# Modulation of a retention block: gates as columns with one transpose, columns in short steps, a VectorE shift for the first sample, contiguous layouts, new orders

## The diff under test

The parts of wmod are stored one after the other, the scale of the first norm (CA) ahead. The scale columns of all samples come from TensorE, 8 instructions right after the load of that part. The shift (SA) of sample 0 comes from VectorE: a product of the transposed weights and a broadcast, activated row of c, and a sum along the row. The other parts, the gates among them, become columns on TensorE in five separate steps. The gates are worked on as 16 columns in 128 partitions; one transposition turns them to rows, which go to DRAM once and come back broadcast. For unit 0 the modulation and the qk product go in two halves by contraction chunk. The identity is loaded right behind the first rows of x. The inputs x, wmod and the qkvg weights and the output have layouts in DRAM in which each partition's part is contiguous. The dummy matmuls between transposition and qk go from 12 to 2, and 13 stand behind qk. All orders are new. Declarations, renamed weight tiles and most of the orders are left out below.

```diff
-SA, CA, GA, SB, CB, GB = range(6)
+CA, SA, GA, SB, CB, GB = range(6)
...
 ORDERS = {
     "SP": steps(
-        "0:rows 0:rows.1 0:rows.2 0:rows.3 1:qb 2:qb 3:qb 4:qb 5:qb 0:out 1:out 6:qb 7:qb 2:out 3:out 4:out 5:out "
-        "6:out 7:out"),
+        "0:rows 0:rows.1 1:qb 2:qb 3:qb 0:out 1:out 4:qb 5:qb 2:out 3:out 6:qb 7:qb 4:out 5:out 6:out 7:out"),
     "PE": steps(
-        "0:cols 0:ht 0:fill.12 0:qk 0:vg 0:qkt 0:vg.1 0:cols.1 1:ht 0:sc 0:rows 0:st 1:qk 0:o 0:o.1 1:vg 1:vg.1 "
-        "0:st.1 0:had 0:yt 1:qkt 2:ht 0:had.1 0:proj 0:had.2 2:vg 2:qk 1:st 0:had.3 0:h2t 2:vg.1 1:sc 2:qkt 0:up "
...
+        "0:cols 0:ht 0:fill.2 0:qk 0:fill.13 0:vg 0:qkt 0:cols.1 0:vg.1 0:cols.2 1:ht 0:cols.3 0:st 0:sc 0:cols.4 "
+        "0:cols.5 1:vg 0:o 0:o.1 0:rows 0:st.1 1:vg.1 1:qk 2:ht 0:yt 0:had 0:had.1 0:proj 1:qkt 2:vg 0:had.2 "
...
     "DVE": steps(
-        "0:stats 0:norm 0:cols 0:wqk 0:hlo 1:stats 0:rope 0:qb 1:norm 0:sc 0:sc.1 0:cols.1 1:hlo 2:stats 0:st "
-        "3:stats 0:ss 1:rope 0:ss.1 0:rows 2:norm 0:y 0:y.1 0:wo 0:st.1 0:ytlo 4:stats 0:w13 2:hlo 0:proj 0:w2 "
...
+        "0:stats 0:norm 0:mul 0:sum 0:cols 0:wqk 0:hlo 1:stats 0:rope 1:norm 0:qb 0:cols.1 1:hlo 2:stats 0:sc "
+        "0:sc.1 0:rows 3:stats 0:st 0:ss 2:norm 0:ss.1 0:wo 0:y 0:y.1 1:rope 0:ytlo 0:st.1 2:hlo 0:w2 0:proj "
...
     "ACT": steps(
-        "0:wqk 0:h 0:wvg 0:vg 0:qkt 0:qb 0:wo 0:kspl 0:vg.1 1:h 0:rows 0:w13 0:w13.1 0:ss 0:w13.2 0:ss.1 1:vg "
-        "1:vg.1 0:yt 2:h 1:kspl 1:qkt 0:w2 0:w2.1 0:w2.2 2:vg 0:h2 2:vg.1 2:kspl 0:up 1:ss 0:hid 0:w2.3 1:ss.1 "
...
+        "0:wqk 0:h 0:wvg 0:vg 0:wo 0:qb 0:w13 0:vg.1 0:kspl 0:qkt 1:h 1:vg 0:ss 0:ss.1 0:rows 1:vg.1 0:yt 2:h "
+        "0:w2 1:qkt 2:vg 0:w2.1 0:w2.2 1:kspl 0:h2 0:w13.1 0:w13.2 0:up 0:w13.3 0:w2.3 2:vg.1 2:qkt 2:kspl 1:ss "
...
     "POOL": steps(
-        "0:stats 0:wvg 1:stats 0:rope 0:w2r 0:w2r.1 2:stats 0:w2r.2 0:ss 0:ss.1 1:rope 0:w2r.3 3:stats 0:proj "
-        "2:rope 2:kspl 1:ss 1:ss.1 0:hid 1:proj 3:rope 0:hid.1 4:stats 2:st 0:hid.2 0:hid.3 2:ss 2:ss.1 5:stats "
...
+        "0:stats 0:wvg 1:stats 0:rope 0:w2r 0:w2r.1 2:stats 0:w2r.2 0:ss 0:ss.1 0:w2r.3 1:rope 3:stats 0:proj "
+        "2:rope 4:stats 2:kspl 1:ss 1:ss.1 0:hid 0:hid.1 2:st 1:proj 3:rope 3:kspl 0:hid.2 0:hid.3 2:ss 2:ss.1 "
...
+def adaln_block_kernel(nc, x, c_t, c_0, w_qk, w_vg, w_o, gnorm, w13, w2, wmod, wmod_cols, ident_in, consts, trig, gate_dram, out):
...
-        gate_row = xn2[0:B].rearrange("b g d -> b (g d)")
+        gate_row = xn2[0:GW, 0, 0:P]
...
             def load_x(u):
-                sp.dma_start(xres[:, u], x[u // 2, u % 2 * UT:(u % 2 + 1) * UT].rearrange("(t p) d -> p t d", p=P)
-                             ).then_inc(in_x0[u].sem, 16)
+                sp.dma_start(xres[:, u], x[:, u]).then_inc(in_x0[u].sem, 16)
 
             sp.dma_start(c_sb[:], c_t).then_inc(in_c.sem, 16)
             load_x(0)
-            for i in range(2):
-                sp.dma_start(wmod_sb[:, :, i * D:(i + 1) * D], wmod[:, :, i * D:(i + 1) * D]).then_inc(in_mod1[i].sem, 16)
             sp.dma_start(ident[:], ident_in).then_inc(in_id.sem, 16)
-            sp.dma_start(raw_qkvg[:, :, 0:QK], w_qkvg[:, :, 0:QK]).then_inc(in_wqk.sem, 16)
-            sp.dma_start(raw_qkvg[:, :, QK:QK + VG], w_qkvg[:, :, QK:QK + VG]).then_inc(in_wvg.sem, 16)
+            sp.dma_start(wmod_sb[:, CA], wmod[:, CA]).then_inc(in_ca.sem, 16)
+            sp.dma_start(c_row[:], c_0).then_inc(in_crow.sem, 16)
+            sp.dma_start(wmod_t[:], wmod_cols).then_inc(in_wt.sem, 16)
+            sp.dma_start(raw_qk[:], w_qk).then_inc(in_wqk.sem, 16)
+            sp.dma_start(raw_vg[:], w_vg).then_inc(in_wvg.sem, 16)
             sp.dma_start(trig_sb[:, 0], trig[:, 0]).then_inc(in_trig[0].sem, 16)
             load_x(1)
             sp.dma_start(raw_w2[:], w2).then_inc(in_w2.sem, 16)
             sp.dma_start(cst[:], consts).then_inc(in_cst.sem, 16)
             sp.dma_start(trig_sb[:, 1], trig[:, 1]).then_inc(in_trig[1].sem, 16)
-            sp.dma_start(wmod_sb[:, :, 2 * D:6 * D], wmod[:, :, 2 * D:6 * D]).then_inc(in_mod2.sem, 16)
+            sp.dma_start(wmod_sb[:, SA:], wmod[:, SA:]).then_inc(in_mod.sem, 16)
             sp.dma_start(gcol[:], gnorm).then_inc(in_gn.sem, 16)
             sp.dma_start(raw_wo[:], w_o).then_inc(in_wo.sem, 16)
             sp.dma_start(raw_13[:, 0], w13[0]).then_inc(in_w13[0].sem, 16)
-            sp.dma_start(xres[:, 2:UNITS], x[1:B].rearrange("b (t p) d -> p (b t) d", p=P)).then_inc(in_xr.sem, 16)
+            sp.dma_start(xres[:, 2:UNITS], x[:, 2:UNITS]).then_inc(in_xr.sem, 16)
             for i in range(1, PIECES):
                 sp.dma_start(raw_13[:, i], w13[i]).then_inc(in_w13[i].sem, 16)
...
+                elif kind == "rows" and k == 0:
+                    sp.wait_ge(a_rows.sem, 1)
+                    sp.dma_start(gate_dram.rearrange("b (q w) -> (b q) w", w=P), gate_row).then_inc(s_gates.sem, 16)
                 elif kind == "rows":
-                    spread = gate_dram.rearrange("b (q w) -> (b q) w", w=GW)
-                    if k == 0:
-                        sp.wait_ge(a_rows.sem, 1)
-                        sp.dma_start(gate_dram, gate_row).then_inc(s_gates.sem, 16)
-                    elif k == 1:
-                        sp.wait_ge(s_gates.sem, 16)
-                        sp.dma_start(gate, spread).then_inc(s_gates.sem, 16)
-                    elif k == 2:
-                        sp.wait_ge(d_rows.sem, 3)
-                        sp.dma_start(spread, gate).then_inc(s_gates.sem, 16)
-                    else:
-                        sp.wait_ge(s_gates.sem, 48)
-                        sp.dma_start(gates[:].rearrange("p b g d -> p (b g d)"), gate_dram.rearrange(
-                            "(o b) n -> o (b n)", o=1).to_broadcast([P, B * 2 * D])).then_inc(s_gates.sem, 16)
+                    sp.wait_ge(s_gates.sem, 16)
+                    sp.dma_start(gates[:].rearrange("p b g d -> p (b g d)"), gate_dram.rearrange(
+                        "(o b) n -> o (b n)", o=1).to_broadcast([P, B * 2 * D])).then_inc(s_gates.sem, 16)
...
-                    sp.dma_start(out[u // 2, par * UT:(par + 1) * UT].rearrange("(t p) d -> p t d", p=P),
-                                 xres[:, u]).then_inc(stored.sem, 16)
+                    sp.dma_start(out[:, u], xres[:, u]).then_inc(stored.sem, 16)
...
+            def columns(ps, parts, done):
+                for n, (part, h) in enumerate(itertools.product(parts, range(KC))):
+                    for kc in range(KC):
+                        mm = pe.matmul(ps[:, n * B:(n + 1) * B], wmod_sb[:, part, kc, h * P:(h + 1) * P], sc_sb[:, kc, :],
+                                       start=(kc == 0), stop=(kc == KC - 1))
+                mm.then_inc(done.sem, 1)
...
                 if kind == "fill":
                     keep_clock(k, False)
+                elif kind == "cols" and k == 0:
+                    pe.wait_ge(a_sc.sem, 1)
+                    pe.wait_ge(in_ca.sem, 16)
+                    columns(pu1, (CA,), t_ca)
...
+                    if k == 1:
+                        pe.wait_ge(in_mod.sem, 16)
+                        pe.wait_ge(d_ca.sem, 1)
+                    at = (pu1, k - 1) if k < 4 else (pacc[:, D:D + GW], k - 4)
+                    columns(at[0][:, at[1] * KC * B:(at[1] + 1) * KC * B], ((SA, SB, CB, GA, GB)[k - 1],), t_cols)
...
+                    pe.wait_ge(in_id.sem, 16)
+                    pe.wait_ge(d_rows.sem, 3)
+                    pe.transpose(pacc[0:GW, 0:P], gate, ident[:]).then_inc(t_rows.sem, 1)
...
+                    if u == 0:
+                        for kc in range(KC):
+                            pe.wait_ge(d_h0lo.sem, kc + 1)
+                            for j in range(2):
+                                of = slice(j * P, (j + 1) * P)
+                                mm = three(pb[:, j * QK:(j + 1) * QK], [((h1_hi[:, kc, of], h1_lo[:, kc, of]),
+                                                                         (wqk_hi[:, kc], wqk_lo[:, kc]))],
+                                           start=(kc == 0 and j == 0), stop=(kc == KC - 1))
+                        mm.then_inc(t_qk.sem, 1)
+                        return
...
+                elif kind == "mul":
+                    dve.wait_ge(a_crow.sem, 1)
+                    dve.wait_ge(in_wt.sem, 16)
+                    dve.tensor_tensor(prod[:], wmod_t[:], c_row[:].unsqueeze(1).to_broadcast([P, KC, D]), ALU.mult
+                                      ).then_inc(d_prod.sem, 1)
+                elif kind == "sum":
+                    dve.wait_ge(d_prod.sem, 1)
+                    dve.reduce_sum(mod_cols[:, 0, 0], prod[:], AX.X).then_inc(d_shift.sem, 1)
                 elif kind == "cols":
-                    dve.wait_ge(t_cols.sem, k + 1)
-                    for n, add in ((2 * k, 0.0), (2 * k + 1, 1.0)):
-                        ins = dve.tensor_scalar(mod_cols[:, :, n, :], pstate[:, n * KC * B:(n + 1) * KC * B].rearrange(
```

(163 more changed lines are left out.)

## The program it belongs to

```python
x = L0_attn_x                                     # (4, 512, 256) float32
mod = (silu(L0_c) @ L0_wmod).reshape(4, 6, 1, 256)
sa, ca, ga, sb, cb, gb = (mod[:, i] for i in range(6))
ga = (2 * (ga >= 0) - 1) * maximum(abs(ga), 0.25)  # gb the same
h = layernorm(x) * (1 + ca) + sa
x = x + ga * retention(h)      # q, k with rope; v, g; 4 heads; gated, normed; @ Wo.T
h = layernorm(x) * (1 + cb) + sb
x = x + gb * ffn(h)            # silu(h W1) * (h W3), Walsh-Hadamard, @ W2.T
```

## Baseline

| what | before |
|---|---|
| median of 3 runs | 259.67 us |
| the profiled execution | 258.86 us, span 256.8 us |
| TensorE busy | 246.6 us (96%), 1928 matmuls |
| VectorE, ScalarE, GpSimd busy | 163.5, 113.7, 134.4 us |
| TensorE busy from 28 to 34 us | 4.64 us |
| TensorE busy from 34 to 40 us | 6.00 us |
| TensorE busy from 40 to 200 us | all of it |
| TensorE busy from 250 to 257 us | 4.13 us |
| transfers | 13.77 MB, 1476 of 11614 packets under 512 bytes |

### Its profile

How to read it: one execution, slowest core, us unless ns; L and a number is a source line. 1 busy time by engine, 2 the same in 40 slices (tenths; PEclk the granted TensorE clock), 3 DMA queues, 4 the chain that set the end, 5 groups by cost and what they waited for, 6 DMA issues and landing times.

```text
span 256.8 us, 5045 instructions
## 1 busy us (share of the span) xinstructions
PE 246.6 (96%) x1928; PEld 232.7 (91%) x1928; DVE 163.5 (64%) x344; ACT 113.7 (44%) x233; POOL 134.4 (52%) x157
## 2 busy tenths in 40 slices
PE   7779899999999999999999999999999989999995
PEld 7666767999999999999999999999999979999995
DVE  3466789988767767458684785477356655544522
ACT  2446564371554435563356175160754235413320
POOL 2299993150729534854437276552754337744250
PEclk9999999999999999999999999999999999999999
DMA  5999240001000010010003000010002200010011
GB/s 161 339 396 376 73 163 20 4 3 41 1 3 0 4 41 0 3 41 4 0 13 112 0 3 0 4 25 18 0 1 56 70 3 25 15 43 0 3 41 41
DMA packets 11614, 13.77 MB, mean 54 GB/s; under 512 B 1476, under 2 KB 9924, under 8 KB 11336
## 3 DMA queue, kind: packets, MB, share of 16 engines
q1 hardware_dynamic: 11592, 13.47, 16.3%
HBM read 9.65 MB, written 2.11 MB: 46 GB/s over the span
## 4 chain that ended last, share of the span: by engine, by line
PE 82%; DMA 5%; SPq 4%; DVE 4%; POOL 3%; issue 1%; ACT 0%; DVEq 0%; ACTq 0%
PE pu L369 35%; PE pacc L369 16%; PE pheads L369 7%; PE pa L369 6%; DMA xres<-x 5%; PE pb L369 3%; PE pheads L376 3%; PE pheads L520 2%; PE pheads L481 2%; PE pheads L522 2%; PE pb L456 1%; PE pstate L369 1%; PE pa L376 1%; DVE xn L746 1%; POOL fly L952 1%
## 5 line engine op out<-in xcount | busy, mean ns | idle before, releaser
L369 PE MATMUL pu<-h_hi,w_hi 128*128 128x256 f32 x256 | 73.3, 286 | 0.0
L369 PE MATMUL pu<-h_hi,w_lo 128*128 128x256 f32 x256 | 72.4, 283 | 0.0
L369 PE MATMUL pu<-h_lo,w_hi 128*128 128x256 f32 x256 | 72.4, 283 | 0.0
L981 POOL TENSOR_TENSOR hid_lo<-hid,hid_hi 128x512 fp32r<-128x512 f32 x31 | 40.1, 1297 | 40.8 <-ACT hid_hi L914 40.7
L369 PEld LDWEIGHTS pu<-h_hi,w_hi 128*128 128x128 f32 x256 | 49.1, 192 | 0.7
L369 PEld LDWEIGHTS pu<-h_lo,w_hi 128*128 128x128 f32 x256 | 49.1, 192 | 0.2
L369 PEld LDWEIGHTS pu<-h_hi,w_lo 128*128 128x128 f32 x256 | 49.0, 192 | 0.0
L909 ACT ACTIVATE silu<-pu 128x512 f32<-128x512 f32 x32 | 18.9, 592 | 41.1 <-PE pu L369 41.0
L369 PE MATMUL pacc<-w_hi,hid_hi 128*128 128x256 f32 x120 | 35.1, 293 | 0.1
L757 DVE TENSOR_TENSOR hid<-silu,pu 128x512 f32<-128x512 f32 x32 | 21.8, 683 | 19.7 <-ACT silu L909 7.5
L369 PE MATMUL pacc<-w_hi,hid_lo 128*128 128x256 f32 x120 | 33.9, 283 | 0.0
(11 more groups left out here) (148 smaller groups left out, 584.3 us busy)
## 6 DMA issues: line engine op xcount, KB each, us to landing
raw<-w SPq DMA_DIRECT2D x4, 512.0 KB, 9.8
out<-xres SPq DMA_DIRECT2D x7, 256.0 KB, 2.4
xres<-x SPq DMA_DIRECT2D x1, 1536.0 KB, 13.7
qb<-qkt SPq DMA_DIRECT2D x24, 64.0 KB, 2.0
raw_w<-w SPq DMA_DIRECT2D x1, 1024.0 KB, 8.0
wmod_sb<-wmod SPq DMA_DIRECT2D x1, 1024.0 KB, 9.6
gates<-gate_dram SPq DMA_DIRECT2D x1, 1024.0 KB
xres<-x SPq DMA_DIRECT2D x2, 256.0 KB, 4.3
```

The source lines that it names most:

```text
L369: mm = pe.matmul(ps, a, c, start=start and n == 0, stop=stop and n == len(ops) - 1, skip_group_check=True)
L981: pool.tensor_tensor(hid_lo[:, k % 2], hid32[:, k % 2], hid_hi[:, k % 2].bitcast(F32), ALU.subtract).then_inc(p_hid.sem, 1)
```

## Timing with the edit

Run time went up by 2.3%.

The changed kernel takes 266.50 us, the median of 4 executions (263.85 to 267.32), against 259.96 us for the kernel before on the same chip (4 executions, 259.46 to 260.35). The ratio is 1.0228, with a 95% interval of 1.018 to 1.0275: slower by over 0.3%, and far outside the range that was predicted. Ratios and their intervals compare only executions within 1.5% of the fastest of the same kernel, while medians here are of all executions.

What follows compares the result with a forecast made beforehand. The prediction took TensorE to bound the kernel and summed 0.3 us (later GpSimd result) + 0.6 us (more work behind it) - 0.5 us (tail gap) to 0.4 us more: 260.1 us, in a range of 258.2 to 261.7 us.

Steps and rivals of the forecast that it cites:

- TensorE bounds the kernel: Whole kernel: TensorE is busy 246.6 of 256.8 us, so what its start loses or wins reaches the end whole.
- Modulation starts at 8.5 to 8.9 us: Start, VectorE: normed rows at 6.83 us, product and sum 1.4 us together, then column copy; modulation was at 8.57 us before.
- The halves let qk start and end 0.8 us earlier: Start of unit 0: going in halves lets the qk product start and end some 0.8 us earlier.
- The GpSimd split: Start: GpSimd's 2.39 us weight split for the gate projections comes perhaps 0.3 us later, as 384 KB more are loaded.
- The point at which TensorE waits for GpSimd's result: At 33.78 us, behind GpSimd's butterflies and inverse roots: TensorE's wait for the result moves by the same 0.3 us.
- ScalarE now waits for late weights: Start: ScalarE waits for output weights ahead of its unit 0 copies; if they land late, the start costs 1.5 us more.
- 0.6 us more of work behind that point: Behind the 33.78 us wait: 1.02 us of Hadamard work added, a 0.44 us transposition moved ahead, 0.6 us more to do.
- The wait before the second norm of unit 6: At 206.50 us: new orders may close TensorE's 0.91 us gap, of which 0.5 us is counted.
- Shorter gate traffic: Gate transfers: making them shorter takes no wait from TensorE.
- the 0.4 us that was forecast: Whole kernel: the net loss, 0.3 + 0.6 - 0.5 us, called no difference that counts.

## Review

### Why the prediction was wrong

The main cause of the measured outcome is TensorE's clock. The changed kernel puts the first step that needs the rest of the modulation weights ahead of the second v and g projection of unit 0, and loads 384 KB more at the start. TensorE stood still for 2.31 us until that load landed at 19.63 us, 1.7 us after that wait its granted clock fell from 1.00 to 0.50, and it stayed there for over 16.8 us in which TensorE was busy without a gap. With 20 dummy matmuls in that place, and nothing else changed, the clock stayed full, TensorE did 109 instead of 66 matmuls in the same 16.8 us, and the kernel took 261.32 us instead of 266.50 us (ratios to the kernel before of 1.0052 and 1.0228, which is 4.6 us of a loss of 5.9 us).

Point by point:

- *TensorE bounds the kernel, and what its start loses reaches the end whole.* This held: the transposition of unit 0's output began 9.3 us later, and the span is 8.7 us longer.
- *Modulation starts at 8.5 to 8.9 us, as the product and the sum cost 1.4 us.* It started at 8.97 us, and both took 0.69 us each. Held, within 0.1 us.
- *The halves let qk start and end 0.8 us earlier.* It started 0.54 us earlier, but ended 0.7 us later, as its matmuls started 0.21 us apart instead of 0.12: the clock was at 0.50 from about 7.7 to 14.6 us. The prediction counted durations at full clock.
- *The GpSimd split comes perhaps 0.3 us later.* It came 0.63 us later, and ended at 14.26 us; TensorE only came to it at 15.38 us, since qk had ended late and 13 dummies, the first of them at half clock, stood ahead. The size was off by 0.3 us, and the early half clock added up to 1.1 us. Neither decided the outcome: with 13 more dummies ahead of qk and 20 ahead of the step that waits for the late load the kernel took 261.10 us, with the 20 alone 261.32 us.
- *The point at which TensorE waits for GpSimd's result (by way of VectorE), 33.78 us, moves by the same 0.3 us.* **This is the step that failed.** It moved to 43.12 us, 9.3 us later, and TensorE no longer waited there. The prediction followed the one chain that had been critical before and assumed that TensorE would get through everything ahead of it in time. It did see that ScalarE now waits for late weights, and priced that at 1.5 us, but it did not ask where TensorE itself would wait for a load in its new order, which came to 2.31 us and was put at nothing, and it took the full clock of the old profile as given. With 20 dummies in the place of that wait, and the clock full from 15.8 us on, the point came at 36.80 us in the profiled execution: of the 9.3 us, 6.3 went with the half clock, and the 3.0 us that stayed are ten times the 0.3 us as well.
- *0.6 us more of work behind that point.* Not measured by itself. In the profiled execution with both sets of dummies the transposition began at 37.00 us, 3.2 us later than before; adding 0.6 and taking off 0.7 us for the gap below gives 3.1 us, and the span was 2.6 us longer than before. The 0.5 us that this leaves over is nearly as large as the term, so it is not confirmed.
- *The wait before the second norm of unit 6, 0.91 us, closes by 0.5 us.* It closed by 0.7 us. Held.
- *Shorter gate traffic takes no wait from TensorE.* No wait of TensorE for the gates shows in either trace. Held.

What is left when the long half clock is gone is a ratio of 1.0052 (1.002 to 1.0083), some 1.3 us, more than the 0.4 us that was forecast, which lies just below that interval. It was not taken apart. The dummies themselves are a candidate: the load landed at about 19.2 us in that kernel, and TensorE was busy with dummies until it began the columns at 20.49 us. The new orders are another.

Did the kernel before keep its clock? Its profiled execution did: from 12 to 24 us TensorE was idle for 2.0 us in it, in pieces of at most 0.94 us, and for 2.3 us in the changed one, in one piece. But 15 of 25 other executions of the kernel before had a mean clock of 0.979 to 0.993, an estimated 4 to 11 us at half clock (twice the missing share of the span), and took 258.93 to 261.22 us with a median of 259.88 us, no more than the ten at 1.00 (259.28 to 260.74, median 260.28). With the 20 dummies alone, a half clock from 9 to 15.8 us cost nothing measurable either. And in the kernel before with 2 instead of 12 dummies ahead of qk, five executions at a mean of 0.98 took 259.98 to 260.65 us, while three at 0.993 took 261.81 to 262.12 us, of which the traced one had its half clock from 23.4 to 26.8 us. This suggests that a half clock costs by where it lies, little in the first 16 us and much behind them; where it lay in the untraced executions is not known. The long one is not among those of the kernel before: its lowest mean clock in 39 executions was 0.974, by the same estimate 13 us at half clock in all, where the changed kernel showed 0.955 to 0.98.

Whether it is the single long wait that brings the fall, and not the idle time in all, was not tried by itself. The changed kernel speaks against a simple rule: its clock fell at 7.7 us too, after waits of only 0.79 and 0.81 us.

Taking the waits away is harder than filling them. With the second v and g projection moved back ahead of the step that needs the late load, the wait for the load was gone, but the next transposition waited 1.4 us for ScalarE, the half clock lasted over 13.3 us, and the kernel took 265.79 us. With the load issued earlier and ScalarE's wait removed too, the clock held from 14.3 to 31.3 us without any dummy added, and fell during waits of 1.8 and 1.4 us for VectorE: 263.84 us, with one execution of four at 259.23 us. In these traces each repair moved the idle time on.

### What to carry to other kernels

When an order or a load is changed ahead of a saturated TensorE, list for every step what it waits for and when that lands: here an empty wait of 2.31 us cost some 4.6 us more than the same wait filled with dummies. Look at the granted clock, and at where a half clock lies, before any count of durations: its mean over the span did not tell the time here. If the matmuls of a stretch start twice as far apart as elsewhere, fill the idle time ahead of it before anything else is judged; breaking it up was not tried. Two executions of one kernel differed by 3% here (261.90 and 270.23 us, with 13 more dummies ahead of the first qk product), so a change near such an edge needs several.

### What the runs showed of the hardware

The granted clock fell to 0.50 around or after idle stretches of TensorE of very different lengths. It fell 1.7 us after one of 2.31 us (changed kernel), within one of 1.7 us (13 more dummies ahead of the first qk product), 2.3 us after one of 1.35 us (second projection moved back ahead of the step that needs the late load), within one of 1.8 us (that load issued earlier as well), and within the second of two, 1.8 and 1.4 us, close together (ScalarE's order changed as well). It fell at 7.7 us in the changed kernel after 0.79 and 0.81 us, but not directly after 1.6 us in the profiled execution of the kernel before (9.5 to 11.1 us), nor after 2.2 us in that kernel with 2 instead of 12 dummies. What exactly decides it is left open. The Trainium skill, "TensorE: Matmul & The Clock Gate", Part 1, states that the array clock has two states, 1.2 and 2.4 GHz, that the slow one is the default and that activity releases it. The traces agree on the two levels, as they show 0.50 and 1.00 of full speed, with matmuls of 512 columns 0.43 and 0.23 us apart.

The surprise was the length of the half clock: over 16.8 us in the changed kernel and over 19.9 us with the 13 more dummies ahead of qk, while TensorE was busy for 16.8 and 19.75 us of them. In other runs it was over after 3.4 us (the kernel before with 2 dummies) and some 6.8 us (the projection moved back and the load issued earlier).

With the layouts in which each partition's part is contiguous, and with shorter gate traffic, the packets went from 11614 to 8295, for slightly more bytes (14.16 instead of 13.77 MB), and from 12 to 24 us the transfers moved 412 GB/s instead of 382; the layouts were not tried by themselves. That did not make up for the bytes added: 384 KB at 412 GB/s are 0.95 us, and the rest of wmod landed about 1.9 us later than before (19.6 against 17.7 us). The other half of the delay was not traced.
